# Row tiles of 8, 24 and seven times 32, with six gathers and a weight split moved

**Trace summary.** One profiled execution on the slowest core, in us unless ns is written; L12 is line 12 of the kernel. 1 busy time (PEld: TensorE's weight loads), 2 busy tenths in 40 slices (PEclk: granted clock), 3 DMA queues, 4 the chain that ended last, 5 costly groups with the idle time before them and its releaser, 6 DMA issues.

```text
span 365.4 us, 4972 instructions; the slowest of 8 cores (356.8 to 365.4 us)
## 1 busy us (share of the span) xinstructions
PE 319.5 (87%) x1203; PEld 215.2 (59%) x1203; DVE 290.1 (79%) x308; ACT 238.3 (65%) x359; POOL 259.3 (71%) x181
## 2 busy tenths in 40 slices
PE   0006397989999999999999999999999999989997
PEld 0004284865666666666566656665666567856686
DVE  0331198799799999999999998999999999898500
ACT  0530464975687679758975987499749858695421
POOL 4777046979699989998999888866866575585210
PEclk9999878989999999999999999999999999999997
DMA  6845289799469768956395739373923230000000
GB/s 184 217 68 134 79 197 207 146 199 209 75 168 219 133 135 202 219 88 138 82 216 90 164 85 210 63 168 80 215 54 101 61 83 2 0 2 2 0 0 2
DMA packets 22945, 42.89 MB, mean 117 GB/s; under 512 B 15445, under 2 KB 17710, under 8 KB 20818
## 3 DMA queue, kind: packets, MB, share of 16 engines
q1 hardware_dynamic: 17590, 38.29, 48.1%
q10 hardware_dynamic: 2767, 3.62, 3.5%
q0 software_dynamic: 2560, 0.66, 2.6%
HBM read 41.89 MB, written 0.97 MB: 117 GB/s over the span
## 4 chain that ended last, share of the span: by engine, by line
PE 68%; issue 8%; ACT 8%; DMA 6%; SPq 5%; DVE 3%; POOL 2%; ACTq 0%; DVEq 0%; POOLq 0%
PE bank L735 27%; PE bank L724 25%; PE bank L712 12%; DMA x_pairs<-x_rows 3%; ACT bank L878 3%; PE bank L759 3%; ACT z_hi_pool L853 3%; DMA embedding_rows<-in_tables,table_row 2%; SPq L498 2%; SPq L504 2%; PE bank L772 2%; DVE z_pool L619 1%; POOL z_lo_pool L411 1%; ACT z_hi_own L853 1%; SPq L492 1%
## 5 line engine op out<-in xcount | busy, mean ns | idle before, releaser
L411 POOL TENSOR_TENSOR z_lo_pool<-z_pool,z_hi_pool 128x1024 fp32r<-128x1024 f32 (+3 forms) x96 | 182.0, 1903 | 58.4 <-ACT z_hi_pool L853 54.1
L735 PE MATMUL bank<-z_full,w_full 128*128 128x512 f32 (+6 forms) x318 | 131.8, 550 | 0.0
L853 ACT ACTIVATE z_hi_pool<-z_pool 128x1024 fp32r<-128x1024 f32 (+3 forms) x98 | 82.9, 859 | 56.9 <-DVE z_pool L619 51.6
L878 ACT ACTIVATE bank<-bank,b 32x512 f32<-32x512 f32 (+1 forms) x135 | 80.5, 597 | 31.0 <-remote 17.2
L448 POOL DMA_INDIRECT embedding_rows<-in_tables,table_row x80 | 76.7, 958 | 29.9 <-DVE z_lo_pool L411 14.2
L735 PEld LDWEIGHTS bank<-z_full,w_full 128*128 128x128 f32 (+3 forms) x318 | 60.0, 191 | 45.4 <-issue 40.7
L619 DVE TENSOR_TENSOR z_pool<-x_wide,bank 128x1024 f32<-128x1024 f32 (+2 forms) x90 | 83.6, 953 | 3.7 <-DVE bank L648 1.5
L724 PE MATMUL bank<-z_hi_pool,w_hi 128*128 128x512 f32 (+5 forms) x169 | 71.6, 428 | 3.5 <-ACT z_hi_pool L853 3.5
L619 DVE TENSOR_TENSOR z_full<-x_wide,bank 128x1536 f32<-128x1536 f32 (+5 forms) x45 | 70.6, 1570 | 0.8 <-PE bank L735 0.8
L724 PE MATMUL bank<-z_hi_pool,w_lo 128*128 128x512 f32 (+5 forms) x169 | 63.1, 377 | 0.0
L712 PE MATMUL bank<-z_lo_pool,w_hi 128*128 128x512 f32 (+5 forms) x169 | 60.6, 428 | 1.0 <-POOL z_lo_pool L411 1.0
(11 more groups left out here) (39 smaller groups left out, 170.8 us busy)
## 6 DMA issues: line engine op xcount, KB each, us to landing
x_wide<-x_rows SPq DMA_DIRECT2D x28, 640.0 KB
x_pairs<-x_rows SPq DMA_DIRECT2D x21, 390.0 KB
x_pairs<-x_rows SPq DMA_DIRECT2D x21, 156.0 KB
top<-in_W ACTq DMA_DIRECT2D x2, 1280.0 KB
x_base<-x_rows SPq DMA_DIRECT2D x21, 78.0 KB
embedding_rows<-in_tables,table_row POOLq DMA_INDIRECT x80
x_wide<-x_rows SPq DMA_DIRECT2D x4, 320.0 KB
x_pairs<-x_rows SPq DMA_DIRECT2D x6, 195.0 KB
```

The source lines that it names most:

```text
L411: eng.tensor_tensor(lo[r], z_of(kind, n)[r, m, cols], hi[r].bitcast(F32), ALU.subtract).then_inc(lo_made[kind], 1)
L735: ins = nc.tensor.matmul(acc[:, cols], w_of, z_full[r, n % FULL_RING, c - c0, cols], start=(c == 0), stop=(final and c == c1 - 1))
L853: nc.scalar.activation(z_hi[kind][r, n % HI_RING[kind], m, 0:COLS[j]], z_of(kind, n)[r, m, 0:COLS[j]], ACT.Copy).then_inc(hi_made[kind], 1)
L878: nc.scalar.activation(h[q * QUARTER:(q + 1) * QUARTER, cols], acc[src, cols], ACT.Relu, bias=bias[src, :]).then_inc(done, 1)
```

**Starting point.**

| what | value |
|---|---|
| time, median of 3 | 365.47 us (364.55 to 366.36) |
| the profiled execution: its time, its span on the slowest core | 366.99 us, 365.4 us |
| TensorE busy | 319.5 us, 87% |
| VectorE busy | 290.1 us, 79% |
| GpSimd busy | 259.3 us, 71% |
| ScalarE busy | 238.3 us, 65% |
| TensorE's share of the chain that ended last | 68% |
| TensorE busy, 0 to 50 us | 12.6 us |
| mean granted clock of this core | 0.975 |

**Reference program.**

```python
e = stack([tbl_f[ids[:, f]] for f in range(39)], axis=1)          # (2048, 39, 16)
h, outs = e, []
for i, S in enumerate([128, 128, 128]):
    Wr = Ws[i].reshape(39, h.shape[1], S)
    out = relu(einsum('bfd,bgd,fgs->bsd', e, h, Wr) + bs[i][None, :, None])
    if i != 2:
        h, direct = out[:, :64], out[:, 64:]
    else:
        direct = out
    outs.append(direct)
z = sum(concatenate(outs, axis=1), axis=-1)                       # (2048, 256)
y = relu(relu(concat([z, dense_ctx], 1) @ W_top1 + b_top1) @ W_top2 + b_top2) @ W_top3
```

**Change tried.** The tiles become 8, 24 and seven times 32 rows, nine as before. That makes 3, 8 and 10 gathers for tiles 0, 1 and 2, in place of 5, 10 and 10. GpSimd gathers tiles 0 and 1, waits until layer 0 of tile 0 is accumulated, issues four gathers of tile 2, and puts the other six one by one behind its next `z_lo`; the gathers of later tiles follow six places later than before, and those of the last tile take five places. GpSimd also makes the first two pool `z_lo`, which VectorE made before. The rest of layer 2's weights is split ahead of layer 1 of tile 0 instead of within it, on ScalarE and on VectorE. Tile 2 is stored and wrapped from SyncE's queue behind the wide load of tile 1. Six bridging matmuls behind layer 0 of tile 0 become nine.

```diff
--- before.py
+++ after.py
@@ -40,7 +40,7 @@
 FULL_ROWS = TILE // DIM
 
 
-TILE_ROWS = (FULL_ROWS // 2,) + (FULL_ROWS,) * (ROWS // FULL_ROWS - 1) + (FULL_ROWS // 2,)
+TILE_ROWS = (FULL_ROWS // 4, FULL_ROWS * 3 // 4) + (FULL_ROWS,) * (ROWS // FULL_ROWS - 1)
 TILES = len(TILE_ROWS)
 LAST = TILES - 1
 FIRST_ROW = [sum(TILE_ROWS[:j]) for j in range(TILES + 1)]
@@ -80,9 +80,9 @@
 FIRST = len(PLAN) - 1
 UNIT = {k: max(n for layer in PLAN for n, kind in layer if kind == k) for k in ("full", "pool", "own")}
 FULL_RING = 2
-BRIDGE = 6
+BRIDGE = 9
 LO_BEHIND = 3
-EARLY_LO = 2
+LATE_GATHERS = 6
 TOP1_AT, TOP2_AT = 9, 15
 
 LO_TWO_LATER = ((1, 0), (2, 4))
@@ -189,9 +189,15 @@
              (LAST, 2, ALL[2])])
 
 
-def gathers_at(j, i):
-
-    return range(i * GATHERS[j] // POOL_UNITS, (i + 1) * GATHERS[j] // POOL_UNITS)
+def gathers_at(slot):
+
+    second = AHEAD - 1
+    if slot < LATE_GATHERS:
+        return second, range(GATHERS[second] - LATE_GATHERS + slot, GATHERS[second] - LATE_GATHERS + slot + 1)
+    ahead, i = divmod(slot - LATE_GATHERS, POOL_UNITS)
+    j = AHEAD + ahead
+    slots = POOL_UNITS if j < LAST else POOL_UNITS - LATE_GATHERS
+    return j, range(min(i * GATHERS[j] // slots, GATHERS[j]), min((i + 1) * GATHERS[j] // slots, GATHERS[j]))
 
 
 def number_units():
@@ -237,7 +243,7 @@
 
 def lo_on_vector(j, layer, u):
 
-    return kind_of(layer, u) == "own" or (kind_of(layer, u) == "pool" and unit_no(j, layer, u) < EARLY_LO)
+    return kind_of(layer, u) == "own"
 
 
 def store_parts(j):
@@ -455,18 +461,20 @@
             nc.gpsimd.tensor_tensor(table_row[:, :], ids_and_starts[:, 0, :], ids_and_starts[:, 1, :], ALU.add
                                     ).then_inc(table_rows_made, 1)
             pool.wait_ge(table_rows_made, 1)
-            for j in range(AHEAD):
+            for j in range(AHEAD - 1):
                 gather(j, range(GATHERS[j]))
-            if EARLY_LO:
-                pool.wait_ge(lo_made["pool"], EARLY_LO)
+
+            wait_accumulated(pool, 0, 0)
+            gather(AHEAD - 1, range(GATHERS[AHEAD - 1] - LATE_GATHERS))
 
             for j in range(TILES - AHEAD):
                 los = [(l, u) for l, u in ORDER if kind_of(l, u) == "pool"]
-                pool.wait_ge(x_stored[j % AHEAD], 16 * in_slot(j, STORES))
                 for i, (layer, u) in enumerate(los):
-                    if not lo_on_vector(j + (layer == 0), layer, u):
-                        make_lo(pool, j + (layer == 0), layer, u)
-                    gather(j + AHEAD, gathers_at(j + AHEAD, i))
+                    make_lo(pool, j + (layer == 0), layer, u)
+                    into, groups = gathers_at(j * POOL_UNITS + i)
+                    if into >= AHEAD and 0 in groups:
+                        pool.wait_ge(x_stored[into % AHEAD], 16 * in_slot(into - AHEAD, STORES))
+                    gather(into, groups)
             for j, layer, us in SEGMENTS[1 + 3 * (TILES - AHEAD):]:
                 for u in us:
                     if kind_of(layer, u) == "pool":
@@ -528,17 +536,15 @@
                 load_wide(0, t0, t1, first_wide_loaded[part])
             for j in range(LAST):
                 wait_z_made(sp, j, 0)
-                if j < 2:
-                    wait_stored(j + 1)
+                if j == 0:
+                    wait_stored(1)
                 load_base(j + 1)
                 sp.wait_ge(x_wrapped, 16 * (j + 1))
                 load_pairs(j + 1)
-                if j == 0:
-                    store_fields(2)
-                else:
+                if j:
                     wait_z_made(sp, j - 1, 2)
                 load_wide(j + 1, 0, X_SLOTS, wide_loaded[(j + 1) % WIDE_RING])
-                if 0 < j < TILES - 2:
+                if j < TILES - 2:
                     store_fields(j + 2)
                     wait_stored(j + 2)
                     wrap_rows(sp, j + 2)
@@ -650,13 +656,12 @@
             dve.wait_ge(x_again_made, 1)
             dve.wait_ge(first_pairs_loaded, 16 * PAIR_GROUPS)
             products(0, 0)
+            weights_lo(2, first=len(W2_FIRST_UNITS))
 
             for j in range(PREV):
                 if j == 0:
                     wait_weights(dve, [0])
                 owed = products(j, 1)
-                if j == 0:
-                    weights_lo(2, first=len(W2_FIRST_UNITS))
                 dve.wait_ge(first_pairs_loaded, 16 * PAIR_GROUPS * (j + 2))
                 dve.wait_ge(x_again_made, j + 2)
                 owed = products(j + 1, 0, owed)
@@ -932,6 +937,9 @@
                 weight_hi(2, u)
             act.wait_ge(biases_loaded, 16 * 3)
             copy_x(0)
+            for u, _, _ in units(2):
+                if u not in W2_FIRST_UNITS:
+                    weight_hi(2, u)
             act.wait_ge(gathered[1], 16 * GATHERS[1])
             for part in store_parts(1):
                 store_part(act, 1, part).then_inc(x_stored[1], 16)
@@ -939,7 +947,6 @@
             wrap_rows(act, 1)
             for step in range(FINISHES):
                 finish(0, 0, step)
-            w2_owed = [u for u, _, _ in units(2) if u not in W2_FIRST_UNITS]
             for j in range(PREV):
                 for i, u in enumerate(split_units(1)):
                     if i == COPY_X_AT:
@@ -949,16 +956,8 @@
                     if i == FINISH2_AT and j:
                         finish2(j - 1)
                     round_z(j, 1, u)
-                    if w2_owed:
-                        weight_hi(2, w2_owed.pop(0))
-                while w2_owed:
-                    weight_hi(2, w2_owed.pop(0))
                 for u in split_units(0):
                     round_z(j + 1, 0, u)
-                if j == 0:
-                    act.wait_ge(x_stored[2], 16 * STORES[2])
-                    act.wait_ge(x_wrapped, 16)
-                    wrap_rows(act, 2)
                 for step in range(FINISHES_AT_ONCE):
                     if step != QUARTERS - 1:
                         finish(j, 1, step)
...
```

More of the change, by code:

```diff
@@ L1045 @@
     ids = given["ids"].reshape(CORES, ROWS, FIELDS)
-    ids_and_starts = np.empty((CORES, P, 2, FIRST_GATHER[TILES]), np.int32)
+    ids_and_starts = np.zeros((CORES, P, 2, FIRST_GATHER[TILES]), np.int32)
     for j in range(TILES):
@@ L1050 @@
         at = slice(FIRST_GATHER[j], FIRST_GATHER[j + 1])
-        ids_and_starts[:, :, 0, at] = of_tile.reshape(CORES, P, GATHERS[j])
+        used = GATHER_FIELDS[j] * TILE_ROWS[j]
+        ids_and_starts[:, :used, 0, at] = of_tile.reshape(CORES, used, GATHERS[j])
         of_tile = np.broadcast_to(starts[places].T[None, :, None, :], of_tile.shape)
-        ids_and_starts[:, :, 1, at] = of_tile.reshape(CORES, P, GATHERS[j])
+        ids_and_starts[:, :used, 1, at] = of_tile.reshape(CORES, used, GATHERS[j])
     dense = np.ascontiguousarray(given["dense_ctx"].reshape(CORES, ROWS, DENSE).transpose(0, 2, 1))
```

**Outcome.** Change in run time: +2.0%.

The changed kernel takes 373.04 us (median of 5 runs, 371.61 to 374.81) beside 365.75 us for the kernel before; over the executions compared the ratio is 1.0205, 95% interval 1.0172 to 1.0239. Its profiled execution took 373.55 us, with a span of 372.0 us on the slowest core, core 1.

A forecast was written before the change was run, and what follows sets the result against it. The prediction took the steady part to be bound by TensorE and the change to act at the start, where TensorE starves. It summed 365.5 - 9.4 (start) + 2 (end) = 358 us, 8 in 10 between 352 and 364.5 us.

The forecast's parts named there:

- The two times that the prediction gave for the start: At the start: layer 0's first ReLU at about 30 us instead of 41.29, layer 1 of tile 1 near 56 instead of 75.37.
- the 9.4 us promised: At the start, before layer 1 of tile 1: TensorE's loss falls from about 53 us to 43.6 us, 9.4 us less.
- the slow issue of `x_pairs`, 1.45 us each: Sync queue, tile 0: six loads take 8.73 us beside gathers; with 11 gathers ending near 18 us, they go at the fast pace.
- the full tiles at 36.00 us each: Steady part: a 32-row tile takes 36.00 us with TensorE busy in all of it, 1.125 us a row.
- The charge of 2 us for the end: End of the kernel: a 32-row last tile doubles `z_lo` (1.27 us) and the last ReLU (0.47 us), partly hidden; 2 us added.
- The way to the slower side that the prediction named: Layer 1 of tile 1 starts only at 64 us and the last full tile exposes 4 us: 368 us; slower overall 0.09.

**Why the prediction was wrong.**

The main cause of the slowdown is that the change issues the gathers of tile 3 and later six places later among GpSimd's `z_lo`, and those of the last tile in pairs. With that one number set from six to none, and everything else of the change kept, the kernel took 365.72 us, 0.9994 times as long as before, in place of 373.04 us.

The two times that the prediction gave for the start came true. It wanted layer 0's first ReLU at about 30 us and layer 1 of tile 1 near 56 us; they came at 28.74 and 56.91 us on the slowest core. But it counted this gain as kept. Tile 2's gathers now start only at 29.41 us, behind layer 0 of tile 0, and its `x_pairs` are issued at 56.48 us; with all ten of these gathers in one go they were issued at 56.15 us, hardly earlier. VectorE, ahead of its data, waited 3.61 us for them. Measured at VectorE's copy of half of h2, which comes once a tile, and with 1.125 us allowed for each row done more or less, only 3.6 us of the 9.4 us promised were left at tile 2.

One reason given for the gain was also too simple. The prediction put the slow issue of `x_pairs`, 1.45 us each, down to the gathers that run beside it. In the kernel before, only cores 5, 6 and 7 issue the six loads in 8.4 to 8.7 us; cores 0 to 4 take 2.4 to 2.7 us with the same 25 gathers running, and had their first ReLU at 34.4 to 36.6 us already. With the tile sizes alone, and 21 gathers, cores 1 and 3 were slow and the others not. In the changed kernel, whose early gathers end before these loads, all eight cores take 2.4 to 2.7 us. The slow pace was seen only while gathers ran, but gathers do not suffice for it. So it was in part luck that all cores had the fast pace, as forecast.

The step that failed is the sum itself: 9.4 us off at the start, 2 us on at the end, and nothing for the middle. The prediction took the full tiles at 36.00 us each because TensorE is busy in all of one, and did not ask when their data arrive. From one tile's copy to the next, two of these steps took 42.29 and 41.17 us on the slowest core. In the first, the sync queue stores tile 4's gathers at 117.22 us (106.35 us without the late gathers), wraps, loads 1 MB of dense weights and only then, at 128.18 us, issues `x_pairs`; VectorE waited 6.33 us. With the dense weights moved behind the last tile's loads the wait went, and the kernel took 1.0083 times as long as before. In the second, two gathers between one `z_lo` and the next put them 4.70 to 4.75 us apart, and from 225 to 262 us VectorE waited 4.4 us and TensorE 3.6 us for GpSimd. With these gathers spread over eleven places the step took 35.99 us, and the kernel 1.0089 times as long as before. With both edits together it was 1.0055 times.

The Trainium skill, page "DMA: Bandwidth & Descriptors", section "Issuing engines are not separate DMA queues", says that transfers started by ScalarE, SyncE or GpSimd run on the same 16 DMA engines and interleave. The trace agrees: from 128 us to 146 us, where VectorE's wait for `x_pairs` ends, the packets of SyncE's loads take 101.9% of 16 engines' time, summed up, and those of GpSimd's gathers 1.4% beside them. With the engines full, the late start of `x_pairs` was not made up on the way.

The charge of 2 us for the end did not show, which matters little beside the 7 us. The last tile's operations did double (`z_lo` from 1.27 to 2.35 us, the last ReLU from 0.47 to 0.69 us), but from the copy of tile 6 to the end the changed kernel took 107.5 us for 16 rows more than the 90.7 us of before, which at 1.125 us a row is 1.2 us less; without the late gathers it took 108.7 us, which is as much as before. The way to the slower side that the prediction named, a late start and an exposed last tile, was not the one that came about.

That the tile sizes cost the 7 us is ruled out by the run that kept them and removed only the late gathers. That run has no wait for data left in the middle and still is no faster than the kernel before, and the record shows where its early lead went. Its core 1 had the first ReLU at 28.32 us, 13.0 us before the slowest core of the kernel before. At the copy of tile 0 it was 11.0 us ahead (51.27 and 62.23 us) with 8 rows, 9.0 us, less done, so 2.0 us of lead were left, and 2.0 us were left at the end (363.4 and 365.4 us). In between, GpSimd issued all ten gathers of tile 2 ahead of its first `z_lo`, and VectorE was idle for 7.7 to 8.0 us on every core. What stays open is whether some other place for tile 2's gathers keeps the lead of the start and leaves the later tiles on time; no run tried one.

**What to carry to other kernels.**

An engine that is busy all the time in a stretch says what sets the pace while the data are there, and nothing of how close they came to being late: before moving a prefetch, follow one tile's chain from gather to first use and note the slack. Here tile 4's `x_pairs` had 24.5 us from last issue to use before the change (136.90 to 161.43 us) and 9.0 us after it (130.85 to 139.88 us), where they took 15.4 us to arrive. A shift of a few places at the start moves every later transfer too, so the middle needs a term in the sum. And when one late transfer is repaired, look for the next one: two holes of 6.4 and 5.2 us gave back only part of their sum.

**What the runs showed of the hardware.**

- The issue of a load of tile 0's `x_pairs` on the sync queue took 0.39 to 0.46 us on most cores and 1.41 to 1.46 us on some, in the same kernel and the same stretch, while gathers ran on GpSimd; the slow cores differed from kernel to kernel. The cause was not found.
- In the changed kernel the six loads of tile 4's `x_pairs` arrived 13.2 to 15.5 us after their last issue on the six cores that waited for them (130.85 to 146.21 us on core 1), with 1 MB of weights issued ahead of them, the wide load straight behind them and the transfer engines full. Without the weights ahead of them it was at most 13.2 us on core 1 (127.24 to 140.44 us).
- Issuing one load of the dense weights took 0.47 us in the middle of the changed kernel, and 8.50 us on core 1 when it stood behind the last tile's wide load, in the run with the weights moved and the last tile's gathers spread. At the same place in the run with the weights moved alone it took 2.40 us. It looks as if an issue is held up while the queue ahead of it holds much that has not been moved; that is not shown, and no run tested it.
